# GNN attention and FFN kernel: VectorE's piece of the next group's table moves from the end of a step to the place before the step's first weighting

### Which function is being tuned?

```python
h = (x @ W.T).reshape(n, H, D)
h_src, h_dst = h[src], h[dst]
alpha = jnp.einsum('ehd,hd->eh', h_src, a_src) + jnp.einsum('ehd,hd->eh', h_dst, a_dst)
enc = jax.nn.relu(edge_attr @ edge_W.T + edge_b).reshape(-1, H, D)
alpha = alpha + jnp.sum(enc * h_dst, axis=-1)
alpha = jnp.where(alpha >= 0, alpha, 0.2 * alpha)
amax = jax.ops.segment_max(alpha, dst, num_segments=n)
ex = jnp.exp(alpha - amax[dst])
denom = jax.ops.segment_sum(ex, dst, num_segments=n)
attn = ex / jnp.maximum(denom[dst], 1e-10)
out = jax.ops.segment_sum(h_src * attn[..., None], dst, num_segments=n)
```

### What does the change do?

`body` gets an argument `between`, which is called after `front(n, 2)` and before `weigh(q, 0)`. The loop over the groups passes `expand` in it instead of calling it after the body. The instructions of VectorE are the same; their order is another.

```diff
-            def body(q, ahead=True):
+            def body(q, ahead=True, between=None):
 
                 n, before = q.next(), q.prev()
                 scores(q)
...
                 fall(q)
                 if ahead:
                     front(n, 2)
+
+                if between:
+                    between()
                 weigh(q, 0)
                 if ahead:
                     front(n, 3)
                 weigh(q, 1)
...
             for i in range(GROUPS - 1):
                 for u in range(turn):
-                    body(straight(RING + i * turn + u))
-                    expand(i, u)
+                    body(straight(RING + i * turn + u), between=lambda: expand(i, u))
```

### Where does the old version spend its time?

One profiled execution on the slowest core, in us unless ns is written; L12 is line 12 of the kernel. 1 busy time (PEld: TensorE's weight loads), 2 busy tenths in 40 slices (PEclk: granted clock), 3 DMA queues, 4 the chain that ended last, 5 costly groups with the idle time before them and its releaser, 6 DMA issues. The chain is left out here.

```text
span 3157.3 us, 36328 instructions
## 1 busy us (share of the span) xinstructions
PE 2300.7 (73%) x8642; PEld 1555.3 (49%) x8642; DVE 2271.1 (72%) x3546; ACT 1026.9 (33%) x2822; POOL 1903.4 (60%) x2041
## 2 busy tenths in 40 slices
PE   0837777777777777777777777777776554579997
PEld 0514445444444444444444444444443332568886
DVE  7958888887878888877788889877776553712223
ACT  2713333333333333333333333233332121433332
POOL 3847777777777767777777777776765442543000
PEclk9957888888878878878887888788877676579999
DMA  8446666666666666657666666675669982210000
GB/s 256 159 137 168 181 180 175 169 177 197 179 179 180 169 176 183 174 166 211 178 175 173 183 175 178 172 209 163 178 169 125 132 104 51 76 31 10 20 20 32
DMA packets 341609, 471.12 MB, mean 149 GB/s; under 512 B 115596, under 2 KB 262718, under 8 KB 341170
## 3 DMA queue, kind: packets, MB, share of 16 engines
q0 software_dynamic: 90000, 262.14, 33.7%
q1 hardware_dynamic: 250578, 206.73, 23.0%
q10 hardware_dynamic: 848, 0.26, 0.0%
HBM read 380.17 MB, written 88.72 MB: 149 GB/s over the span
## 5 line engine op out<-in xcount | busy, mean ns | idle before, releaser
L1005 POOL DMA_INDIRECT src_in<-t_node_rows,rec_in x1760 | 1679.3, 954 | 768.6 <-issue 526.3
L1067 PE MATMUL p_sum<-weighted,hot 128*128 128x264 f32 x3520 | 1125.7, 475 | 319.6 <-issue 180.3
L1067 PEld LDWEIGHTS p_sum<-weighted,hot 128*128 128x128 f32 x3520 | 795.0, 236 | 652.0 <-issue 324.0
L1208 DVE SCALAR_TENSOR_TENSOR prod<-p_enc,near 128x512 f32<-128x512 f32 x880 | 561.7, 678 | 83.9 <-ACT near L1134 78.7
L1258 DVE TENSOR_TENSOR weighted<-src_in,p_turn 128x1024 f32<-128x1024 f32 x440 | 533.9, 1214 | 119.1 <-PE p_turn L1056 79.9
L1212 DVE TENSOR_REDUCE dots<-prod 128x32 f32<-128x1024 f32 x440 | 536.9, 1220 | 15.2
L1045 PE MATMUL p_pick<-win,hotT 128*128 128x272 f32 x880 | 384.2, 524 | 41.6 <-DMA win<-t_node_rows 39.1
L1134 ACT COPY near<-p_pick 128x272 f32<-128x272 f32 x440 | 169.8, 386 | 712.1 <-PE p_pick L1045 712.1
L1155 ACT COPY sums<-p_sum 128x264 f32<-128x264 f32 x440 | 164.5, 374 | 715.5 <-PE p_sum L1067 711.2
L1038 PE MATMUL p_enc<-expander,attrT 30*128 30x256 bf16 x1760 | 319.4, 308 | 48.1 <-DMA attrT<-t_block_attr 47.8
L1038 PEld LDWEIGHTS p_enc<-expander,attrT 30*128 30x128 bf16 x1760 | 174.3, 121 | 170.2 <-issue 92.2
(11 more groups left out here) (334 smaller groups left out, 1798.7 us busy)
## 6 DMA issues: line engine op xcount, KB each, us to landing
win<-t_node_rows SPq DMA_DIRECT2D x440, 136.0 KB
t_block_sums<-sums SPq DMA_DIRECT2D x110, 528.0 KB
places<-t_block_places SPq DMA_DIRECT2D x110, 256.0 KB, 5.5
src_in<-t_node_rows,rec_in POOLq DMA_INDIRECT x1760, 2.8
attrT<-t_block_attr SPq DMA_DIRECT2D x330, 36.0 KB
t_node_rows<-out_rows SPq DMA_DIRECT2D x49, 136.0 KB, 1.8
x<-in_x SPq DMA_DIRECT2D x4, 1536.0 KB, 24.7
out_x<-x SPq DMA_DIRECT2D x48, 128.0 KB
```

What stands on the lines that cost most here:

```text
L1005: pool.indirect_dma_start(src[:, q.par, b, k, :], None, scr["rows"], bass.IndirectOffsetOnAxis(ap=rec_i[:, q.s % ROWS_RING, b, k:k + 1], a ...
L1067: last = nc.tensor.matmul(p_sum[b % 2][:, 0:ROW], hot[:, q.par, b, :], weighted[:, b, k, :], start=(k == 0), stop=(k == W - 1))
L1208: nc.vector.scalar_tensor_tensor(prod[:, 2 * half:2 * half + 2, :], p_enc[(PAIRS * b + half) % len(p_enc)][:, :, :], 0.0, near[:, q.par, b ...
```

### How fast was the old version?

| what | value |
|---|---|
| median of 3 runs | 3145.75 us (3144.19 to 3148.55) |
| profiled execution | 3159.1 us, span 3157.3 us |
| TensorE busy | 2300.7 us (73%) |
| VectorE busy | 2271.1 us (72%) |
| GpSimd busy | 1903.4 us (60%) |
| ScalarE busy | 1026.9 us (33%) |
| the 1760 gathers (L1005) | 1679.3 us busy, 954 ns each |

### Faster or slower?

New time over old: 1.0086, so slower.

The kernel with the change took 3174.73 us (median of 10 runs, 3162.37 to 3188.57) against 3149.82 us of the kernel before in the same series (3136.34 to 3160.23). The ratio is 1.0086, with a 95% interval of 1.0063 to 1.0109: slower by 0.86%, or about 27 us of 3150 (20 to 34). The medians are 24.9 us apart; the ratio goes by the means of the ten runs, which are 27 us apart. The profiled execution took 3170.5 us, with a span of 3168.7 us.

A forecast was written before the change was run, and what follows sets the result against it. The prediction took GpSimd's gathers and what releases them, not VectorE's busy time, to set the pace. A loss of 8 us less a gain of 3 us gave about 3151 us, with a range of 3134 to 3180 us.

The forecast's parts named there:

- the pieces cost next to nothing where they stood: VectorE's 57 pieces, some 105 us in all, were said to fill its wait for gathered rows at almost no cost.
- the change removes nothing: On VectorE: no work goes; it only gets a piece to do while waiting for ScalarE's weights, 0.49 us in one step.
- the weighting of block 0 would be 1.4 us late: On VectorE: the first two weightings were to come 1.9 - 0.5 = 1.4 us later.
- The gain: VectorE starts the scores up to 0.5 us earlier in about 5 of 18 steps: 8 us at most, 3 us counted.
- The slack ahead of block 0: On GpSimd, two steps on: 1.5 us in the step shown, said to just cover the weighting's delay there.
- GpSimd's wait of 11.8 us for a weighting in 18 steps: Sign that in other steps GpSimd already waits for a weighting, so the slack may not cover the delay: 11.8 us.
- TensorE's later sums of blocks 0 and 1: On TensorE: these sums were to fall into its wait for the next row maxima; no cost was counted.
- The term of 0.25 us for a step: Estimated loss from later weightings, partly taken by the later near-rows wait: 14 us at most, 5 to 10 likely.
- The prediction's rival: VectorE's late scores hold up the loop; 0.3 us earlier gives 17 us back, 3129 us; faster by over 0.2%: chance 0.24.

### Why the prediction had the direction right and the size too small

The main cause: the piece of about 1.9 us stands ahead of the weighting of block 0 and makes it end 1.4 us later (16.11 us after the scores instead of 14.73), in 57 steps. GpSimd, which sets the pace, then comes late to the gathers two steps on. With the piece moved to just behind that weighting, and nothing else changed, the kernel took 1.0017 times the time of before instead of 1.0086. That shows the place of the piece to be the cause; that the late weighting holds GpSimd is shown for about half of the loss, as told below the list.

- That the pieces cost next to nothing where they stood, and that the change removes nothing, held. They had filled VectorE's wait for the gathered rows, and that wait grew from 16.4 to 37.5 us in 18 steps when they left it.
- That the weighting of block 0 would be 1.4 us late held to 0.02 us.
- The gain, VectorE reaching the scores up to 0.5 us earlier in 5 of 18 steps, put at 3 us, did not come. After the change VectorE waited for the gathered rows ahead of the scores in 18 of 18 steps (13 before), so reaching them earlier is worth nothing: the scores begin when the gathers have landed.
- The slack ahead of block 0, the time by which its weighting may be late before a gather waits for it, was read as 1.5 us, from the end of the weighting to the start of the gather. That step failed. No gather in these traces started less than 0.90 us after its weighting. In the mean of the steps with a piece the distance was 1.83 us before the change, so 0.9 us of it was slack and the delay was 1.4. GpSimd's idle time ahead of block 0 rose from 0.00 to 0.23 us. GpSimd's wait of 11.8 us for a weighting in 18 steps was also read as a sign of this: none of it stood ahead of block 0, and 9.6 us stood ahead of block 2, whose weighting comes just behind the scores in both kernels.
- That TensorE's later sums of blocks 0 and 1 cost nothing, because they "fall into its wait for the next row maxima", failed too. TensorE makes the near rows for block 0 two steps on behind the sum of block 0, in its own order, and they release the gathers of block 1. They became 2.9 us late (18.49 to 21.40): 1.4 from the weighting, and most of the rest because TensorE, idle for 2.4 us ahead of it in the mean instead of 0.6, did the sum at a mean granted clock of 0.65 instead of 1.00 and in 3.22 us instead of 2.02. The idle time ahead of block 1 rose from 0.00 to 0.34 us.
- The term of 0.25 us for a step, cut to "5 to 10 us likely" for what later waits take back, was therefore mis-sized. The idle time of GpSimd did rise by only 0.26 us for a step, 0.93 to 1.19 us. But the term had no place for the gathers that the piece slows: block 3's took 5.06 us instead of 4.70. The step became 0.34 us longer, 19 us over 57 steps in the profiled executions, and the kernel 27 us (20 to 34) by the ratio. The rise forecast was 5 us, a fifth of that. The range reached 34 us above the kernel before, further than any term of the sum; that it held the measured 3174.73 us is owed to its width and not to the sum.
- The prediction's rival, that VectorE's late scores are the brake and that starting them earlier gives 17 us back, did not happen, for the reason in the third point.

How the loss divides: when the late weighting could reach GpSimd neither by the buffer of block 0 nor by the near rows (a third buffer, and near rows ahead of the sum), the two orders of VectorE differed by 0.42% instead of 0.86%. Each way cut alone left 0.52% (third buffer) and 0.47% (near rows first); they work side by side, and a gather freed of one wait meets the other. Each of the two single differences has 0.3 either way, so the three are too close to be told apart. What part the lower clock has in it stays open. With unused matmuls that kept TensorE busy ahead of the sum of block 0, that sum was back at 2.00 us and the idle time ahead of block 1 at 0.01 us, and the kernel was no faster (1.0099). But these matmuls also put off the start of the sum by 0.4 us, and the sum of block 2 took 3.57 us instead of 3.17, so the gain may be hidden by what they cost.

The other half is argued to be the slower gathers. In the pair with both ways cut, the one leg of the loop from scores to scores that got longer was block 3's, by 0.34 us; but other legs were shorter, and the step was only 0.11 us longer, 6 us over 57 steps against the 13 us of the 0.42%. So the traces cover about half of what is left. With the piece at the end of the step its neighbours are the gathers of block 0, which it also slowed (4.91 us against 4.76 in steps without a piece), and a later wait could take that up; block 3's gathers are the last that the next scores wait for. That this is the rest of the cause is not shown: no run took the slowing away by itself.

The gathers' own slowing is plain in the traces: in the kernel after, 1.41 us from one start to the next beside a piece instead of 1.27, in the mean. On a possible mechanism, the Trainium skill, page "SBUF — State Buffer", section "Who interferes with whom", says that VectorE and GpSimd share a pair of ports, and that a DMA issued by GpSimd can be held up because its descriptors can't be made meanwhile. The traces agree that gathers beside a piece are slower, and in the kernels before and after the slowing never passed the length of one VectorE instruction: a gather of 0.95 us became at most 1.36 us beside a COPY_PREDICATED of about 0.63 us, and 2.48 us beside a TENSOR_TENSOR of 1.76 us. That the ports are what holds them is not shown by any run here.

### What carries over to other kernels?

Work that an engine does "between two steps" may be standing in a wait that costs nothing; before moving it, look at what is released by the instruction that it will now stand ahead of, one buffer turn on, and on every engine that follows in program order. Measure slack from the lag at which a release really starts the next instruction (here 0.8 to 0.9 us for a gather), not from the end of the releasing instruction. And when one of two waits in parallel is removed, look for the time at the next one before calling it the cause.

### What did the runs show of the hardware?

- A gather on GpSimd started at the earliest 0.81 us after the near rows and 0.91 us after the weighting that released it, and idle time of such a wait can be booked as "issue" (0.56 us ahead of a gather that started 0.91 us after its weighting).
- In the kernels before and after, a gather that took 0.95 us by itself took up to 1.36 us beside a VectorE COPY_PREDICATED of about 0.63 us and up to 2.48 us beside a TENSOR_TENSOR of 1.76 us on 128x1536 elements, with both inputs in SBUF.
- TensorE idle for 2.51 us was granted 0.50 of its clock for the whole of the next sum (3.86 us for 8 matmuls; 2.02 us at 1.00). The Trainium skill, page "TensorE: Matmul & The Clock Gate", section "What's actually happening", says that the gated clock has two levels, 1.2 and 2.4 GHz, and that recent activity sets which; the trace agrees. With 12 unused matmuls ahead of it the sum was at 1.00 in all 57 steps, in 2.00 us, while the sum of block 2 later in the step took longer, 3.57 us instead of 3.17.
- Making the near rows ahead of the sum of block 0 made the kernel before faster by itself, ratio 0.9943 (0.9923 to 0.9962).
